# Clearing a layer's semaphores inside the next layer, and rotating the key tiles of the second query half, in a six-layer network on eight cores

## The chip, the cores and the metric

The kernel runs on the 8 cores of one Trainium2 chip, each core with its own copy of the program and its own share of the tokens; the cores exchange nothing. The metric is the device time of the slowest core, in microseconds, and a time shown is the median of several runs. The engines are PE (TensorE: matmuls, with PEld for weight loads), DVE (VectorE), ACT (ScalarE), POOL (GpSimd) and SP (SyncE, which here issues DMAs and clears semaphores).

## The reference

Six residual layers on x of shape (2, 1024, 256): x = x + layer(layernorm(x)), the ffn layers with a factor 0.5.

```python
x = x + 0.5 * L0_ffn(layernorm(x))      # mixture of 8 SwiGLU experts, top 2, and a shared one
x = x + L0_attn(layernorm(x))           # softmax attention, 16 heads, 4 key heads, head size 16
x = x + 0.5 * L0_ffn(layernorm(x))
x = x + 0.5 * L1_ffn(layernorm(x))      # ternary weights
x = x + L1_attn(layernorm(x))           # squared scores, causal
x = x + 0.5 * L1_ffn(layernorm(x))
```

The part that the second half of the change touches is the softmax attention. Its mask is added to the scores and not a cut: every query sees every key, and an earlier key has 1 added to its score.

```python
scores = einsum('btkgd,bskd->bkgts', qg, k) * scale
scores = scores + tril(ones(T, T))
p = softmax(scores, axis=-1)
out = einsum('bkgts,bskd->btkgd', p, v)
```

## The kernel before

Each core computes the first four layers for all 1024 tokens of its batch (8 tiles of 128) and the last two for two tiles of its own. A layer is one or more blocks. In a block every engine has its own instruction list, the lists meet through semaphores, and at the end of a block all five engines wait for one another. A layer (`Core.layer`, L101) gives its semaphores back at its end, by a block of its own in which SP clears them (L106 to L111) while the other engines only meet; then the next layer's first block starts. There are six layers, and so six such clearing blocks, the last one after the output is stored.

The softmax attention (`softmax_attention`, L1216 on) has a main loop of 64 steps r. `ev = r // 8` is one of eight events, a half of the queries (512 columns) with one of four key heads; `st = r % 8` is the key tile of 128 keys. In a step:

- PE makes four score products (`score`, L1376: 128 keys by 512 queries, for four heads), into four banks;
- ACT takes the exponential of two banks at a time (L1499), two instructions a step, into one of two buffers `pt`;
- on the steps that `own` names, POOL multiplies (`mask`, L1636) the 128 columns of each head whose queries are in the same tile as the keys by `mask_factor`, which is the added 1 on the diagonal tile. For all other tile pairs the added 1 comes in by extra rows of the stacked keys and queries (`k_tiles`, `q_tiles`);
- PE multiplies by the values (`pv`, L1389), one step later, since in each step the scores of r come ahead of the PV of r - 1.

A query half has four tiles, so in each event four of the eight steps have a mask: steps 0 to 3 of the events 0 to 3, and steps 4 to 7 of the events 4 to 7. The softmax needs a row maximum per query; these are computed three pairs of heads ahead by PE (L1363) and DVE (L1525, L1528), beside the steps 0 to 51, and put into the query stack by POOL (L1619 to L1629), a DVE transpose (L1543) and DMAs of SP (L1681).

Beside the later steps other work is hung in by hand (`Beside`, by step): at steps 52 to 56 the output projection of the first four token tiles (turn L1707, ACT copy L1714, product L1724, DVE add L1729 and statistics L159), and from step 56 on the layer norm of the next layer for these tiles: DVE's small operations (L415 to L423) at 56, a power on POOL (L428) at 56, DVE's four normalise instructions (L438) at 57, PE's turns (L452) at 58 and 60, ACT's and DVE's copies (L457, L461) behind them. After the loop come the sums' copy (L1464), a turn (L1397) and the last division (L1555, L1558); then a block for the second half of the projection (`attention_out`), and then the second mixture of experts.

Of the kernel before, what the change touches and what calls it, by code (L numbers as in the profile page):

```python
# [7 lines left out]
P = 128  # L8
# [21 lines left out]
NKV = 4  # L30
# [50 lines left out]
class Core:  # L81


    def __init__(self, nc):
        self.nc = nc
        self.stack = ExitStack()
        self.used = []
        self.n = 0

    def sb(self, ctx, name, shape, dt):  # L90
# [2 lines left out]

    def sem(self, name):
        self.n += 1
        handle = self.stack.enter_context(self.nc.semaphore(f"{name}_{self.n}"))
        self.used.append(handle)
        return handle

    @contextmanager  # L100
    def layer(self):  # L101

        outer, self.stack, self.used = self.stack, ExitStack(), []
        with self.stack:
            yield
            with self.nc.Block() as block:  # L106

                @block.sync
                def _(sp):
                    for numbers in runs(handle.num for handle in self.used):  # L110
                        sp.sem_clear(numbers)  # L111

        self.stack = outer


def load_start(k, dram, X, C, L, W, raws):
# [436 lines left out]
def experts(k, X, PS, XH, XL, W, C, stat_done, beside, squared=None, loads=()):  # L553
# [10 lines left out]
    with ExitStack() as ctx:  # L564
# [24 lines left out]
        with nc.Block() as block:  # L589

            @block.sync
            def _(sp):
                for dst, src, loaded in loads:
                    sp.dma_start(dst, src).then_inc(loaded, 16)

# [244 lines left out]
def ternary_ffn(k, X, PS, XH, XL, WQ, C, hs, norm, stat_done, beside, out, NCH, CH):  # L840
# [4 lines left out]
    with ExitStack() as ctx:  # L845
# [25 lines left out]

        with nc.Block() as block:  # L872

            if out is not None:
                @block.sync
                def _(sp):
                    xv = out.rearrange("(i p) d -> p i d", p=P)
                    for n in range(NCH):
                        tiles = slice(n * TPC, (n + 1) * TPC)

                        sp.wait_ge(y_added, TPC * (n + 1))
                        sp.dma_start(xv[:, tiles, :], X[:, tiles, :]).then_inc(k.stored, 16)
                    sp.wait_ge(k.stored, 16 * NCH)
# [332 lines left out]
def softmax_attention(k, PS, C, L, dram, X, XT, norm, rope, QS, KS, VA, PP, O, WQ, squares, out, beside, constant_rows):  # L1216
# [16 lines left out]
    with ExitStack() as ctx:  # L1233
# [48 lines left out]
        PO = PS[:, 6, :]  # L1282
        V = PS[:, 6, :]
        norm.banks = (PS[:, 7, :], PS[:, 6, :])
        own = [r % ST // TPC == r // ST // NKV for r in range(STEPS)]

        def stacks_done(eng, last):

# [16 lines left out]
        with nc.Block() as block:  # L1305

            @block.tensor
            def _(pe):
# [56 lines left out]
                def score(r, g):  # L1365
                    ev, st = r // ST, r % ST
                    half, unit, e = ev // NKV, ev % NKV, g % 2
                    if r:
                        pe.wait_ge(exp_done, 2 * (r - 1) + g // 2 + 1)
                    p = ev * GRP // 2 + g // 2  # L1370
                    if st == 0:
                        pe.wait_ge(mrow[p % 2], 128 * (p // 2 + 1))
                        if unit == 0:
                            pe.wait_ge(constant_rows["q", half], 32)
                    rows = slice(HALF * e, HALF * e + KROWS)
                    pe.matmul(PS[:, g, :], KS[rows, unit, st * P:(st + 1) * P], QS[rows, p, :],  # L1376
                              start=True, stop=True).then_inc(score_ready, 1)

                def pv(r):
# [6 lines left out]
                    if st == 0 and ev:  # L1386
                        pe.wait_ge(os_ready, ev)
                    for g in range(GRP):
                        mm = pe.matmul(PO[32 * g:32 * g + 32, :], VA[:, ev % NKV, st, :], PT[:, r % 2, g, :],  # L1389
                                       start=(st == 0), stop=True, skip_group_check=True)  # L1390
                    mm.then_inc(pv_done, 1)

# [262 lines left out]

            @block.sync
            def _(sp):
                sp.dma_start(bo[:, :], dram["bo"]).then_inc(bias_loaded, 16)
                sp.dma_start(out.Wo[:, :, :], dram["wo"]).then_inc(out.loaded, 16)
                stacks_done(sp, KEYS_STACKED - 1)  # L1660
# [149 lines left out]
def feature_project(k, PS, L, XT, norm, QX, KT, VA, spare):  # L1810
# [14 lines left out]
    with ExitStack() as ctx:  # L1825
# [13 lines left out]
        SD = k.sb(ctx, "deviation", [GR, 2, CH], F32)  # L1839
        RS = spare[0:GR, 0:2 * CH].rearrange("p (a n) -> p a n", a=2)  # L1840
        with nc.Block() as block:

            @block.gpsimd
            def _(pool):
# [610 lines left out]
```

## Time and profile before

| | |
|---|---|
| median of 3 runs | 666.33 us (665.09 to 666.43) |
| the profiled execution, its own time | 664.98 us |
| its span, slowest core (6) | 663.0 us |
| spans of the eight cores | 659.4 to 663.0 us |
| PE busy | 542.3 us (82%) |
| DVE, ACT, POOL busy | 443.0, 369.4, 195.5 us |
| mean granted TensorE clock, core 6 | 0.928 |

A span runs from a core's first instruction to its last; 2.0 us of the time lie around it. A busy time is what the engine worked, over the whole span, and says nothing of a single stretch. Times in rows are from the start of the span.

### The profile page before, as it was taken

The numbers are of one execution on the slowest core, as the hardware profiler recorded it, in microseconds if no ns is written. First come the engines' busy times: TensorE is split into PE (matmuls) and PEld (weight loads), VectorE is DVE, ScalarE is ACT, GpSimd is POOL, SyncE is SP. The second block draws the span as 40 slices with busy tenths as digits, with TensorE's granted clock in tenths as the row PEclk, the third lists the DMA queues.
The fourth block names the chain that finished last, engine by engine and source line by source line (L and its number), as shares of the span: only waits on it lengthen the run. The fifth ranks groups of instructions, "written<-read, shape, count | busy, mean of one in ns | idle before, by whom it ended". The sixth has DMA issues, their size and how long they took to land. (4 is left out here: it accounts for less than half of the span.)

```text
span 663.0 us, 9513 instructions; the slowest of 8 cores (659.4 to 663.0 us)
## 1 busy us (share of the span) xinstructions
PE 542.3 (82%) x3294; PEld 248.9 (38%) x3310; DVE 443.0 (67%) x934; ACT 369.4 (56%) x564; POOL 195.5 (29%) x207
## 2 busy tenths in 40 slices
PE   0588879778989999999986589889697859899956
PEld 0334445532422222222232335455354535343334
DVE  3479997756669889999831468998676534362234
ACT  0656543336568888888876144533274505377724
POOL 1107775240014532131233000781055540000004
PEclk9699999887979999999999789999899959889979
DMA  8480000000000000000000000000000000000000
GB/s 231 135 261 1 1 0 1 0 25 11 9 1 10 1 2 1 3 0 1 2 1 0 1 1 1 0 1 1 0 1 1 1 1 0 0 17 1 1 1 16
DMA packets 8275, 12.36 MB, mean 19 GB/s; under 512 B 3700, under 2 KB 6324, under 8 KB 7972
## 3 DMA queue, kind: packets, MB, share of 16 engines
q1 hardware_dynamic: 7700, 11.24, 5.6%
q10 hardware_dynamic: 528, 0.52, 0.3%
q8 instruction: 26, 0.43, 0.3%
q14 instruction: 21, 0.17, 0.1%
HBM read 11.43 MB, written 0.26 MB: 18 GB/s over the span
## 5 line engine op out<-in xcount | busy, mean ns | idle before, releaser
L1499 ACT ACTIVATE pt<-banks 128x1024 f32<-128x1024 f32 x128 | 124.2, 1028 | 7.4 <-PE banks L1376 7.4
L1528 DVE TENSOR_REDUCE maxima<-banks 128x1 f32<-128x512 f32 x156 | 100.0, 682 | 12.5 <-PE banks L1363 12.2
L613 PE MATMUL banks<-x_high,w 128*128 128x512 f16 x208 | 81.9, 394 | 5.3 <-DVE moe_s L698 3.5
L613 PE MATMUL banks<-x_low,w 128*128 128x512 f16 x208 | 81.7, 393 | 0.0
L1389 PE MATMUL banks<-pt,v_aug 128*32 128x512 f32 x512 | 69.7, 616 | 9.4 <-POOL pt L1636 7.3
L1363 PE MATMUL banks<-k_stack,q_stack 48*128 48x512 f16 x206 | 67.2, 398 | 5.7 <-DVE o L1558 1.4
L635 PE MATMUL banks<-w,moe_h_halves 128*128 128x256 bf16 x416 | 55.4, 277 | 16.1 <-DVE moe_h_halves L703 13.1
L1376 PE MATMUL banks<-q_stack,k_stack 58*128 58x512 f16 x256 | 65.6, 392 | 0.7 <-ACT pt L1499 0.6
L680 ACT ACTIVATE moe_s<-banks 128x512 f32<-128x512 f32 x52 | 30.7, 595 | 49.7 <-PE banks L613 49.6
L1636 POOL TENSOR_TENSOR pt<-pt,mask_factor 128x512 f32<-128x512 f32 x32 | 40.5, 1265 | 49.0 <-ACT pt L1499 49.0
L635 PEld LDWEIGHTS banks<-w,moe_h_halves 128*128 128x128 f16 x416 | 39.1, 99 | 36.4 <-DVE moe_h_halves L703 22.0
L703 DVE TENSOR_TENSOR moe_h_halves<-moe_h,moe_h_halves 128x512 f16<-128x512 f32 x52 | 51.1, 983 | 1.4 <-ACT moe_h_halves L669 0.8
L669 ACT ACTIVATE moe_h_halves<-moe_h 128x512 f16<-128x512 f32 x52 | 32.6, 627 | 30.4 <-DVE moe_h L711 28.6
L1458 ACT ACTIVATE positive_difference<-banks 128x512 f32<-128x512 f32 x50 | 29.2, 596 | 31.6 <-PE banks L1363 31.4
L698 DVE SCALAR_TENSOR_TENSOR moe_s<-banks,moe_scale,moe_s 128x512 f32<-128x512 f32 x52 | 38.5, 743 | 10.9 <-PE banks L613 6.7
L1363 PEld LDWEIGHTS banks<-k_stack,q_stack 48*128 48x128 f16 x206 | 17.2, 94 | 68.7 <-DVE maxima L1528 25.3
L1525 DVE CUSTOM_DVE_ANT_0 positive_difference<-banks,positive_difference 128x512 f32<-128x512 f32 x50 | 33.7, 684 | 11.5 <-PE banks L1363 11.0
L896 PE MATMUL banks<-x_high,wq_ternary 128*128 128x512 f16 (+1 forms) x96 | 34.0, 365 | 6.5 <-PEq L106 5.3
L711 DVE TENSOR_TENSOR moe_h<-banks,moe_s 128x512 f32<-128x512 f32 x52 | 35.4, 681 | 2.5 <-remote 1.3
L2139 ACT ACTIVATE pt<-banks 128x512 f32<-128x512 f32 x48 | 28.3, 598 | 11.8 <-PE banks L2098 10.8
L896 PE MATMUL banks<-x_low,wq_ternary 128*128 128x512 f16 (+1 forms) x96 | 33.9, 365 | 0.0
L1619 POOL TENSOR_SCALAR max_scaled<-row_maxima 128x8 f32<-128x8 f32 x16 | 3.7, 233 | 100.2 <-DVE row_maxima L1536 99.9
(324 smaller groups left out, 960.0 us busy)
## 6 DMA issues: line engine op xcount, KB each, us to landing
w<-in_w SPq DMA_DIRECT2D x3, 832.0 KB, 9.8
w_gate_up<-in_w_gate_up SPq DMA_DIRECT2D x1, 2048.0 KB, 11.1
q_stack<-max_rows SPq DMA_DIRECT2D x128, 0.5 KB
w_proj<-in_w_proj SPq DMA_DIRECT2D x1, 1024.0 KB, 14.2
x<-in_x SPq DMA_DIRECT2D x1, 512.0 KB, 7.5
x<-in_x ACTq DMA_DIRECT2D x1, 512.0 KB, 8.7
wqk<-in_wqk SPq DMA_DIRECT2D x1, 512.0 KB, 10.6
copies<-in_copies SPq DMA_DIRECT2D x1, 512.0 KB, 5.9
```

The costliest lines, as they stand in the source:

```text
L613: mm = pe.matmul(PS[:, bank, :], w[:, d, cols], src[:, d, n * CH:(n + 1) * CH], start=(d == 0 and q == 0), stop=(d == 1 and q == 1))
L635: mm = pe.matmul(Y[:, j, :], HP[:, b, part, j * P:(j + 1) * P], W["w2"][:, c, :], start=(c == 0 and part == 0 and j % 2 == 0), stop=(c == ...
L698: dve.scalar_tensor_tensor(out=S[:, b, :], in0=PS[:, 2 + s % 2, :], scalar=hs.scale[:, c:c + 1], in1=S[:, b, :], op0=ALU.mult, op1=ALU.mul ...
L703: dve.tensor_tensor(HP[:, s % 2, 1, :], H[:, s % 2, :], HP[:, s % 2, 0, :], ALU.subtract).then_inc(halves_ready, 1)
L711: dve.tensor_tensor(H[:, s % 2, :], PS[:, 4, :], S[:, s % RING, :], ALU.mult).then_inc(h_ready, 1)
L896: mm = pe.matmul(PS[:, bank, 0:CH], GU[:, d, cols_at(off + c * P, P)], src[:, d, n * CH:(n + 1) * CH], start=(d == 0 and q == 0), stop=(d ...
L1363: pe.matmul(take("max", a), QS[rows, p, j * P:(j + 1) * P], keys, start=True, stop=True).then_inc(a_ready, 1)
L1376: pe.matmul(PS[:, g, :], KS[rows, unit, st * P:(st + 1) * P], QS[rows, p, :], start=True, stop=True).then_inc(score_ready, 1)
L1389: mm = pe.matmul(PO[32 * g:32 * g + 32, :], VA[:, ev % NKV, st, :], PT[:, r % 2, g, :], start=(st == 0), stop=True, skip_group_check=True)
L1499: act.activation(PT[:, r % 2, heads, :], PS[:, heads, :], ACT.Exp).then_inc(exp_done, 1)
L1528: dve.tensor_reduce(M[:, p, cols_at(TPC * e + j, 1), half], PS[:, RING["max", a][0], :], X_AX, ALU.max).then_inc(max_done, 1)
L1636: pool.tensor_tensor(probs, probs, factor[:, :].unsqueeze(1).broadcast_to([P, GRP, P]), ALU.mult).then_inc(masked, 1)
```

## The change

It has two parts. First, the clearing block at the end of a layer is gone. A layer's semaphores stay taken until the layer behind it has ended, and are cleared by SP at the start of that layer, in the first block that has a list for SP (`clear_retired`). The last layer's semaphores are not cleared by the program.

```diff
-        with self.stack:
-            yield
-            with self.nc.Block() as block:
-
-                @block.sync
-                def _(sp):
-                    for numbers in runs(handle.num for handle in self.used):
-                        sp.sem_clear(numbers)
-
-        self.stack = outer
+        semaphores, self.semaphores = self.semaphores, ExitStack()
+        with self.stack:
+            yield
+        assert not self.retired
+        self.held.close()
+        self.held, self.retired, self.used = self.semaphores, self.used, []
+        self.stack, self.semaphores = outer, semaphores
+
+    def clear_retired(self, sp):
+        for numbers in runs(handle.num for handle in self.retired):
+            sp.sem_clear(numbers)
+        self.retired = []
```

`clear_retired(sp)` is the first thing on SP in `experts`, `ternary_ffn`, `feature_project` and `softmax_attention`.

Second, the events 4 to 7 take the key tiles in another order: 4, 5, 6, 7, 0, 1, 2, 3. So the tiles that need the mask come first in these events too.

```diff
-        own = [r % ST // TPC == r // ST // NKV for r in range(STEPS)]
+        own = [r % ST < TPC for r in range(STEPS)]
+
+        def key_tile(r):
+            return (r + TPC * (r // ST // NKV)) % ST
...
-                    pe.matmul(PS[:, g, :], KS[rows, unit, st * P:(st + 1) * P], QS[rows, p, :],
+                    pe.matmul(PS[:, g, :], KS[rows, unit, key_tile(r) * P:(key_tile(r) + 1) * P], QS[rows, p, :],
...
-                        mm = pe.matmul(PO[32 * g:32 * g + 32, :], VA[:, ev % NKV, st, :], PT[:, r % 2, g, :],
+                        mm = pe.matmul(PO[32 * g:32 * g + 32, :], VA[:, ev % NKV, key_tile(r), :], PT[:, r % 2, g, :],
```

Lines of the changed kernel have other numbers: the mask L1636 is L1651 there, PV L1389 is L1404, scores L1376 are L1391, turns of the norm L452 are L457, its power L428 is L433.

On SP, from the end of the softmax attention to the second mixture of experts (L1305 ends the attention's block, L111 is a clear, L106 the clearing block's end), before:

```order
L1681 DMA q_stack<-max_rows 2x4x32 x7
L1305 UNCONDITIONAL_BRANCH
L108 UNCONDITIONAL_BRANCH [waits barrier_Pool_Activation_PE_DVE_SP_release]
L111 ISA
L106 UNCONDITIONAL_BRANCH
L591 UNCONDITIONAL_BRANCH [waits barrier_Pool_Activation_PE_DVE_SP_release]
```

and now:

```order
L1697 DMA q_stack<-max_rows 2x4x32 x7
L1320 UNCONDITIONAL_BRANCH
L596 UNCONDITIONAL_BRANCH [waits barrier_Pool_Activation_PE_DVE_SP_release]
L117 ISA
L594 UNCONDITIONAL_BRANCH
```

The clear has moved behind the branch into the next layer's block, and one wait for all engines is gone.

On POOL, in the events 6 and 7 to the end of the loop's block, before (the first three rows are the last max rows, L428 is the next layer's norm):

```order
L1619 TENSOR_SCALAR max_scaled<-row_maxima 128x8 [waits row_max_296]
L1627 CAST max_parts<-max_scaled 128x4x2 [waits mt_turned_300,rest_step_297]
L1629 TENSOR_TENSOR max_parts<-max_scaled,max_parts 128x4x2 [waits rest_step_297]
L1636 TENSOR_TENSOR pt<-pt,mask_factor 128x4x128 [waits exp_done_304] x4
L428 TENSOR_TENSOR ln_moe_w_115<-ln_moe_w_114,neghalf 128x4 [waits ln_moe_var_ready_118]
L1636 TENSOR_TENSOR pt<-pt,mask_factor 128x4x128 [waits exp_done_304] x4
L1305 UNCONDITIONAL_BRANCH
```

and now:

```order
L1651 TENSOR_TENSOR pt<-pt,mask_factor 128x4x128 [waits exp_done_304] x4
L1634 TENSOR_SCALAR max_scaled<-row_maxima 128x8 [waits row_max_296]
L1642 CAST max_parts<-max_scaled 128x4x2 [waits mt_turned_300,rest_step_297]
L1644 TENSOR_TENSOR max_parts<-max_scaled,max_parts 128x4x2 [waits rest_step_297]
L1651 TENSOR_TENSOR pt<-pt,mask_factor 128x4x128 [waits exp_done_304]
L433 TENSOR_TENSOR ln_moe_w_115<-ln_moe_w_114,neghalf 128x4 [waits ln_moe_var_ready_118]
L1651 TENSOR_TENSOR pt<-pt,mask_factor 128x4x128 [waits exp_done_304] x3
L1320 UNCONDITIONAL_BRANCH
```

Event 6's four masks have moved ahead of the last max rows, and of event 7's four one stands ahead of the norm's power and three behind it, where all four stood far behind it.

On PE, steps 59 to 61 of event 7 (each PV is four rows, the first with the wait; `masked` is POOL's mask), before:

```order
L1397 MATMUL banks<-identf,o_sums 128x128 x3
L1376 MATMUL banks<-q_stack,k_stack 128x512 [waits exp_done_304,norm_done_311,max_done_289]
L1376 MATMUL banks<-q_stack,k_stack 128x512 [waits exp_done_304] x3
L1389 MATMUL banks<-pt,v_aug 32x512 [waits exp_done_304]
L1389 MATMUL banks<-pt,v_aug 32x512 x3
L452 MATMUL banks<-identf,ln_ffn_xn 128x128 [waits ln_moe_hi_ready_122,ln_moe_xn_ready_120,ln_moe_lo_ready_123,norm_done_311,max_done_289]
L452 MATMUL banks<-identf,ln_ffn_xn 128x128 x3
L1376 MATMUL banks<-q_stack,k_stack 128x512 [waits exp_done_304] x4
L1389 MATMUL banks<-pt,v_aug 32x512 [waits masked_306,exp_done_304]
L1389 MATMUL banks<-pt,v_aug 32x512 x3
```

and now:

```order
L1412 MATMUL banks<-identf,o_sums 128x128 x3
L1391 MATMUL banks<-q_stack,k_stack 128x512 [waits exp_done_304,norm_done_311,max_done_289]
L1391 MATMUL banks<-q_stack,k_stack 128x512 [waits exp_done_304] x3
L1404 MATMUL banks<-pt,v_aug 32x512 [waits masked_306,exp_done_304]
L1404 MATMUL banks<-pt,v_aug 32x512 x3
L457 MATMUL banks<-identf,ln_ffn_xn 128x128 [waits ln_moe_hi_ready_122,ln_moe_xn_ready_120,ln_moe_lo_ready_123,norm_done_311,max_done_289]
L457 MATMUL banks<-identf,ln_ffn_xn 128x128 x3
L1391 MATMUL banks<-q_stack,k_stack 128x512 [waits exp_done_304] x4
L1404 MATMUL banks<-pt,v_aug 32x512 [waits exp_done_304]
L1404 MATMUL banks<-pt,v_aug 32x512 x3
```

The order of PE's instructions is the same; the wait for the mask has moved from the PV of step 60 to that of step 59, ahead of the norm's second turn.

## Rows read from the trace of the kernel before

**Rows 1.** Stretches: length, busy us and count by engine, granted clock, DMA share, GB/s.

```profile
190.90:365.50 174.60, 156.34 (x1037) 40.08 (x1033) 131.93 (x272) 141.87 (x168) 57.98 (x80) 0.98 0.01 2
```

**Rows 2.** Timeline at three seams: start, length, engine, line, [idle before <-releaser].

```profile
136.90 0.17 DVE L415 TENSOR_TENSOR ln_softmax_w<-token_stats 128x4 f32<-128x4 f32 x1 [0.67 <-PEq L106]
...
365.07 0.42 DVE L1558 TENSOR_TENSOR o<-banks,rden 128x256 f32<-128x256 f32 x1
365.81 0.85 PE L1707 MATMUL banks<-identf,o 128*128 128x128 f32 x6 [1.17 <-PEq L1305]
...
379.54 0.69 DVE L461 TENSOR_TENSOR x_low<-banks,x_high 128x512 f16<-128x512 f32 x1 [0.16 <-ACT x_high L457]
381.23 0.21 PE L305 MATMUL banks<-gate_parts,x_high 128*128 128x24 bf16 x2 [2.36 <-PEq L106]
```

**Rows 3.** Stretches of eight and of four steps, columns as in rows 1.

```profile
213.45:234.45 21.00, 19.43 (x134) 4.82 (x132) 18.71 (x39) 17.86 (x23) 10.35 (x15) 1.00 0.01 1
276.44:297.45 21.01, 19.43 (x134) 4.75 (x132) 19.22 (x38) 17.85 (x23) 6.10 (x10) 1.00 0.01 1
213.45:224.67 11.22, 9.91 (x69) 2.55 (x68) 9.52 (x21) 9.12 (x13) 5.50 (x7) 1.00 0.00 0
318.57:329.02 10.45, 9.69 (x66) 2.31 (x65) 9.18 (x20) 8.62 (x11) 0.71 (x4) 1.00 0.02 4
329.02:341.35 12.33, 10.66 (x70) 4.30 (x68) 2.92 (x9) 8.99 (x13) 5.71 (x7) 1.00 0.00 0
```

**Rows 4.** Waits in 329.02:341.35: us in total, times, longest.

```profile
PE banks L1389 <- POOL pt L1636: 1.5, 2, 1.0
```

**Rows 5.** Timeline of PE, from step 51 to the loop's end.

```profile
327.98 0.66 PE L1397 MATMUL banks<-identf,o_sums 128*128 128x128 f32 x4 [0.41 <-DVE maxima L1528]
348.20 0.63 PE L452 MATMUL banks<-identf,ln_ffn_xn 128*128 128x128 f32 x4 [0.88 <-DVE ln_ffn_xn L438]
351.67 1.06 PE L1389 MATMUL banks<-pt,v_aug 128*32 128x512 f32 x8
...
362.15 1.06 PE L1389 MATMUL banks<-pt,v_aug 128*32 128x512 f32 x8 [1.45 <-POOL pt L1636]
```

**Rows 6.** The last block's end on SP: ns min/median/max, first and last start.

```profile
L872 SPq EVENT_SEMAPHORE  x1: 17/17/17, 662.5 to 662.5; - x1
```

**Rows 7.** Timeline of ACT in event 7.

```profile
343.94 3.77 ACT L1499 ACTIVATE pt<-banks 128x1024 f32<-128x1024 f32 x4 [0.17 <-PE banks L1376]
349.35 3.92 ACT L1499 ACTIVATE pt<-banks 128x1024 f32<-128x1024 f32 x4
353.85 1.94 ACT L1499 ACTIVATE pt<-banks 128x1024 f32<-128x1024 f32 x2
356.21 1.94 ACT L1499 ACTIVATE pt<-banks 128x1024 f32<-128x1024 f32 x2 [0.43 <-PE banks L1376]
358.73 1.94 ACT L1499 ACTIVATE pt<-banks 128x1024 f32<-128x1024 f32 x2 [0.58 <-PE banks L1376]
```

**Rows 8.** Timeline of POOL in event 7.

```profile
345.51 1.05 POOL L428 TENSOR_TENSOR ln_moe_w<-ln_moe_w,neghalf 128x4 f32<-128x4 f32 x1 [4.24 <-DVE ln_moe_w L423]
360.74 1.26 POOL L1636 TENSOR_TENSOR pt<-pt,mask_factor 128x512 f32<-128x512 f32 x1 [1.25 <-ACT pt L1499]
```

**Rows 9.** Normalise L438 on DVE, timelines and the line's group (ns min/median/max).

```profile
346.67 1.38 DVE L438 TENSOR_SCALAR ln_ffn_xn<-x,ln_moe_w,ln_moe_w 128x256 f32<-128x256 f32 x4 [1.23 <-POOL ln_moe_w L428]
...
483.60 1.42 POOL L967 TENSOR_TENSOR ff_ss<-ff_ss,ff_sq 128x512 f32<-128x512 f32 x1
483.81 2.33 DVE L438 TENSOR_SCALAR ln_ffn_xn<-x,ln_ffn_w,ln_ffn_w 128x256 f32<-128x256 f32 x4
...
L438 DVE TENSOR_SCALAR ln_ffn_xn<-x,ln_ffn_w,ln_ffn_w x8: 399/403/1361, 457.8 to 485.7; 128x256 f32<-128x256 f32 x8
```

**Rows 10.** Two stretches: core 6, then core 4; columns as in rows 1.

```profile
351.33:365.57 14.24, 8.47 (x62) 2.30 (x62) 2.40 (x5) 8.84 (x10) 5.05 (x4) 1.00 0.00 0
356.00:366.00 10.00, 6.73 (x25) 4.14 (x26) 1.08 (x3) 1.75 (x4) 1.16 (x1) 0.56 0.00 0
```

More of the change, by code:

```diff
@@ L86, in __init__ @@
         self.stack = ExitStack()
-        self.used = []
+        self.used, self.retired = [], []
+        self.held, self.semaphores = ExitStack(), ExitStack()
         self.n = 0
@@ L95, in sem @@
         self.n += 1
-        handle = self.stack.enter_context(self.nc.semaphore(f"{name}_{self.n}"))
+        handle = self.semaphores.enter_context(self.nc.semaphore(f"{name}_{self.n}"))
         self.used.append(handle)
@@ L592, in _ @@
             def _(sp):
+                k.clear_retired(sp)
                 for dst, src, loaded in loads:
@@ L872, in ternary_ffn, with _ @@
         with nc.Block() as block:
+            if out is None:
+                @block.sync
+                def _(sp):
+                    k.clear_retired(sp)
             if out is not None:
@@ L876, in _ @@
                 def _(sp):
+                    k.clear_retired(sp)
                     xv = out.rearrange("(i p) d -> p i d", p=P)
@@ L1657, in _ @@
             def _(sp):
+                k.clear_retired(sp)
                 sp.dma_start(bo[:, :], dram["bo"]).then_inc(bias_loaded, 16)
@@ L1841, in feature_project, with _ @@
         with nc.Block() as block:
+            @block.sync
+            def _(sp):
+                k.clear_retired(sp)
             @block.gpsimd
```

## The prediction

> **What bounds the kernel now.** I first cut the span into its layers. The largest stretch is the main loop of the softmax attention, 174.6 us in which PE is busy for 156, ACT for 142 and DVE for 132 [rows 1]: three engines near their limit, POOL at a third. No other stretch is touched by the second part of the change; the first part touches the seams between layers. So I read the seams next, then the loop.
>
> At a seam every engine waits for every other one. Where one block simply follows another, the last DVE instruction ends at 365.49 (365.07 + 0.42) and PE starts at 365.81: 0.32 us [rows 2]. Where a layer ends there are two such meetings, with the clearing block between them, and the gap is wider: DVE stands 0.67 before the softmax layer, and before the second MoE it is 1.00 from DVE's end at 380.23 (379.54 + 0.69) to PE's start at 381.23 [rows 2].
>
> The loop has 64 steps, eight to an event (one half of the queries with one key head). A step is four scores on PE, two exponentials on ACT, on half of the steps a mask on POOL, and the PV products on PE. The stretches below are cut at the first exponential of a step. While key maxima run beside the steps (steps 0 to 51), an event lasts 21.00 with its masked steps first (213.45:234.45) and 21.01 with them last (276.44:297.45) [rows 3]: DVE and PE have as much to do either way, and the reader is to see that the mask is covered there. From step 52 the maxima are gone, and PE stands for POOL: 1.5 us in two waits in steps 52 to 55 [rows 4], and 1.45 before the PV of the last step, at 362.15 [rows 5].
>
> **The change part by part.** *The clears.* Six clearing blocks go, five between layers and one after the output. What remains of a seam is one meeting of the engines and, beside the next layer's work, the clear itself on SP, which has nothing urgent there. Over the plain seam's 0.32, the two gaps above hold 0.35 and 0.68. The three other seams I take at the smaller, 0.35. Five seams: 0.35 + 0.68 + 3 x 0.35 = 2.1. At the end the meeting after the output is over at 662.5 [rows 6] and the span ends at 663.0; what lies between is the clearing block, 0.4 or 0.5, of which I take 0.4. Together **-2.5**. From below, the five seams could be worth nothing, if something else holds the next layer's first instruction; nothing in these gaps shows such a thing, so I keep 2.5.
>
> *Events 4 and 5* (steps 32 to 47): masked steps first instead of last, 21.00 against 21.01: **0**.
>
> *Event 6.* Steps 52 to 55 lose their masks, and with them PE's two waits, 1.5 [rows 4]. Each of these steps has, besides scores and PV, an output projection on PE, so PE is what the step waits for and the 1.5 is saved in full. Steps 48 to 51 get masks, with maxima beside them. The nearest rows: four masked steps at the start of an event last 11.22, event 6's unmasked ones 10.45 [rows 3], so the cost is at most 0.77. At the end of these steps PE stands 0.41 for DVE's last maxima at 327.98 [rows 5], and had no other work: part of a delay of PE disappears there. I take half, +0.4: **-1.1**, between -1.5 and -0.7.
>
> *Event 7* is harder, because the layer norm of the next layer runs in it. Its steps 60 to 63 lose their masks. Now the exponentials of steps 61, 62 and 63 start at 353.85, 356.21 and 358.73, so the first two take 2.36 and 2.52; those of steps 59 and 60, which wait for no mask, run back to back, 3.92 for four, 1.96 a step [rows 7]. That saves 0.4 + 0.56. The last PV starts at 362.15 [rows 5]; without a mask it can follow the last exponential, which ends at 358.73 + 1.94 = 360.67, so at 360.8: 1.35. In all -2.3.
>
> Against it stand the masks of steps 56 to 59. POOL takes them in order with the norm's power (1.05 us from 345.51 [rows 8]). The mask of step 57 finds its exponentials done at about 345.9 (343.94, the first of four in [rows 7], and 1.94 for two), but stands behind that power, from 346.6 to 347.9 (a mask takes 1.26 [rows 8]). Behind it on PE: the PV of step 57, then the turn of the normalised tile (L452), which now starts at 348.20 [rows 5], and behind that the scores of step 59, for which ACT waits. PV takes 1.0 before the turn can go: 347.9 + 0.15 + 1.0 = 349.05, 0.85 later.
>
> There is a second way to the same turn. DVE's four normalise instructions (L438) start at 346.67, just behind the start of that mask, and take 1.38 [rows 9]. Of the eight that the ffn's norm has, one took 1361 ns instead of about 400: the first of the four from 483.81, while POOL's L967 (both inputs in SBUF, like the mask's) ran from 483.60 for 1.42 [rows 9]; it ended 0.15 behind it. So the four would begin at 347.9 and end at about 349.3, and the turn go at 349.4: 1.2 later instead of 0.85. I take **+1.2**. The Trainium skill ("SBUF — State Buffer", section "Who interferes with whom") says that VectorE and GpSimd share one pair of SBUF ports under an exclusive lock, and that the one that comes second is blocked for the whole instruction. This speaks against the change; the row agrees with it, at 0.95 us over the usual 0.4. By the row one instruction is late and the sum is the one above; by the rule any of the four can be blocked for a whole mask, which is the second rival below.
>
> The mask of step 59 holds its PV. A PV with no mask starts 0.4 after its exponentials (351.67 [rows 5], the two of step 59 ending at 349.35 + 1.94 = 351.29), with a mask it needs 1.26 + 0.2: about 1.1 later. Behind it on PE is the second turn (L452), behind that the scores of step 61: **+1.1**. The masks of 56 and 58 I cost at nothing: the first delays the first scores of step 58, while the turn behind them has 0.9 to spare (it waits for DVE), the second is over when PE, late already, comes to its PV. Event 7: 1.2 + 1.1 - 2.3 = **0**. Bounds: from -1.45 (no lock, step 59 hidden) to +2.2 (the normalise caught by a second mask, +1.3, and only the last PV's 1.4 gained).
>
> The max rows of the last event are stored by DMAs that SP issues from DVE's transposes at steps 49 to 52; four masks put these back by what the steps are late, 0.4 to 0.8, and they are 0.3 to 0.5 us earlier by the seams. I cost them at nothing. SP's other new instruction, a clear ahead of its loads, comes earlier than it did.
>
> **Sum.** -2.5 + 0 - 1.1 + 0 = **-3.6 us**. The profiled execution took 664.98, which gives 661.4; it lies 1.35 under the median of the runs, 666.33, and on that median the forecast is **662.7**. A difference under 0.2% (1.3 us) is about what a measurement of this kernel can't tell from none.
>
> **The rivals.** *Event 7 pays too.* Nothing catches the normalise and step 59's mask is hidden: -1.45 more, **661.2**. For it: POOL is idle from 346.6 to 353 now. Against: the turn waits for the normalise already, so there is no slack at 348.2.
>
> *The normalise is caught twice.* If the mask of step 58 gets in between the four L438, they end another 1.3 later, and with them the turn: **664.0**. For it: the one row where the two met. Against: the exponentials of step 58 end after 348.3, when the DVE should be among its four, and it may hold POOL off instead. By the rule of the Trainium skill cited above, only the order of the two starts decides it.
>
> *The seams were not the wait.* If the next layer's first instruction is held by something that ran beside the clearing block, the five seams give nothing: 662.7 + 2.2 = **664.9**. For it: in one seam POOL's part took twice as long as elsewhere (0.68 over plain). Against: in the other gap and at the end the extra is the same, 0.35 to 0.4, whatever follows.
>
> *Slower: TensorE's clock.* Core 6 has the full granted clock, 2.4 GHz, to the end of the loop, while core 4, which does the same work, has 0.56 of it in 356 to 366 [rows 10]: mostly the lower level, after steps in which PE stood for masks. If event 7's new waits (PE idle before 349 and before the second turn) make the clock fall at the start of step 60 on all slow cores, PE's work of the last stretch, 8.47 us in 351.33:365.57 [rows 10], is done at the lower level and takes twice as long: up to +8.5, **671.2**. It decides from +4.9 on. Against: PE is as busy there as in the steps ahead of it, and the masks that made it stand at the end are gone.
>
> **How the numbers follow.** Forecast 0.50, event 7 pays 0.20, caught twice 0.15, seams hidden 0.10, clock 0.05. The first three are faster by over 0.2%, the fourth in half of its cases, so faster 0.88, same 0.07, slower 0.05. Cases 1 to 4 reach from 661.2 to 664.9 on the median; the runs shown lie up to 1.35 under it, so the range goes from 660.0 to 665.2.
>
> **What the profile after would show.** Six clearing blocks fewer, and seams at about 0.3 to 0.5; if a seam is still 0.7, the first part is wrong there. Events 4 and 5 at 21.0. Steps 52 to 55 at about 10.8 instead of 12.33 [rows 3], with no wait of PE for POOL. The first L452 turn about 1.2 later relative to its step 56, with an L438 that lasts over 1 us; the PV of step 63 straight behind its exponentials. It would make me wrong if the masks of 48 to 51 cost more than 0.8, or if the clock of the slow cores falls in event 7.

## The result, and the profile after

The changed kernel takes 659.71 us (658.81 to 660.47, 4 runs) against 665.71 (664.93 to 666.43, 4 runs): ratio 0.991, interval 0.989 to 0.9929, so 6.0 us less. The forecast was 662.7, the range 660.0 to 665.2: the direction was right, the gain larger than forecast, and the time lies 0.3 under the range. The profiled execution fell from 664.98 to 659.93, its span from 663.0 (core 6) to 658.1 (core 5). In the three later sittings some executions, of the kernel before too (7 of 17, 17 of 23 and 15 of 17), have two or more cores some 10 us longer, with TensorE at its lower level through the squared attention in the traces that show it, and these are left out of the times, differences and means below.

The time is that of the slowest core and so follows a few stretches of one core. The mean over the cores of all runs is steadier: 661.2 to 661.5 for the kernel before in the three later sittings, 653.8 for the changed one, about 7.4 less.

The spread over the cores grew: spans were 659.4 to 663.0 before and are 651.4 to 658.1 now. That is the first sign that something other than the edits moved.

First the seams, in the timeline of the changed kernel, answering to [rows 2], and the last block's end on SP, answering to [rows 6]:

```profile
136.05 0.17 DVE L420 TENSOR_TENSOR ln_softmax_w<-token_stats 128x4 f32<-128x4 f32 x1 [0.32 <-PEq L594]
...
377.28 0.69 DVE L466 TENSOR_TENSOR x_low<-banks,x_high 128x512 f16<-128x512 f32 x1 [0.16 <-ACT x_high L462]
...
378.29 0.21 PE L310 MATMUL banks<-gate_parts,x_high 128*128 128x24 bf16 x2 [1.68 <-PEq L1767]
```

```profile
L878 SPq EVENT_SEMAPHORE  x2: 17/17/17, 530.1 to 658.1; - x2
```

DVE stands 0.32 ahead of the softmax layer, and between DVE's end at 377.97 (377.28 + 0.69) and PE's start at 378.29 there are 0.32: both are the plain seam now. The span ends with the last block's meeting, at 658.1.

Then the loop: the stretches of the changed kernel, cut at the first exponential of a step, answering to [rows 1, 3] (length, busy us and count of PE, PEld, DVE, ACT, POOL, granted clock). They are the loop, events 4 and 5, the two halves of event 6, and event 7 with what follows to the block's end:

```profile
191.22:365.03 173.81, 156.40 (x1037) 40.44 (x1033) 132.61 (x272) 141.86 (x168) 57.95 (x80) 0.98 0.01 2
276.74:297.73 20.99, 19.42 (x134) 4.81 (x132) 18.72 (x39) 17.85 (x22) 6.36 (x11) 1.00 0.01 1
297.73:318.72 20.99, 19.42 (x134) 4.81 (x132) 18.72 (x39) 17.86 (x22) 6.37 (x11) 1.00 0.01 1
318.72:329.50 10.78, 9.75 (x67) 2.50 (x65) 9.06 (x19) 8.63 (x11) 5.51 (x7) 1.00 0.02 3
329.50:340.18 10.68, 10.52 (x70) 4.24 (x68) 2.92 (x9) 8.99 (x13) 0.65 (x3) 1.00 0.00 0
340.18:365.03 24.85, 17.23 (x122) 5.01 (x120) 7.95 (x20) 17.46 (x21) 6.08 (x5) 1.00 0.00 1
```

Event 7 alone is longer, and in the same stretch of the kernel before DVE is busy for less with as many instructions:

```profile
341.35:365.65 24.30, 17.05 (x122) 4.99 (x120) 6.05 (x20) 17.46 (x21) 6.10 (x5) 1.00 0.00 1
```

DVE's extra 1.90 us have one source. The timelines of the changed kernel in event 7, DVE and POOL first, then PE and ACT, answering to [rows 5, 7 to 9], and then the group of the four normalise instructions (ns min/median/max):

```profile
345.50 3.27 DVE L443 TENSOR_SCALAR ln_ffn_xn<-x,ln_moe_w,ln_moe_w 128x256 f32<-128x256 f32 x4 [1.23 <-POOL ln_moe_w L433]
...
344.35 1.05 POOL L433 TENSOR_TENSOR ln_moe_w<-ln_moe_w,neghalf 128x4 f32<-128x4 f32 x1 [0.89 <-DVE ln_moe_w L428]
345.37 1.26 POOL L1651 TENSOR_TENSOR pt<-pt,mask_factor 128x512 f32<-128x512 f32 x1
347.03 1.27 POOL L1651 TENSOR_TENSOR pt<-pt,mask_factor 128x512 f32<-128x512 f32 x1 [0.41 <-ACT pt L1514]
...
346.77 1.06 PE L1404 MATMUL banks<-pt,v_aug 128*32 128x512 f32 x8 [1.61 <-POOL pt L1651]
348.92 0.63 PE L457 MATMUL banks<-identf,ln_ffn_xn 128*128 128x128 f32 x4 [1.08 <-DVE ln_ffn_xn L443]
...
353.50 1.06 PE L1404 MATMUL banks<-pt,v_aug 128*32 128x512 f32 x8 [1.04 <-POOL pt L1651]
...
361.53 1.06 PE L1404 MATMUL banks<-pt,v_aug 128*32 128x512 f32 x8 [0.64 <-ACT pt L1514]
...
345.02 1.94 ACT L1514 ACTIVATE pt<-banks 128x1024 f32<-128x1024 f32 x2 [0.31 <-PE banks L1391]
349.58 0.60 ACT L462 ACTIVATE x_high<-banks 128x512 f16<-128x512 f32 x1 [2.63 <-PE banks L457]
```

```profile
L443 DVE TENSOR_SCALAR ln_ffn_xn<-x,ln_moe_w,ln_moe_w x4: 401/837/1431, 345.5 to 348.4; 128x256 f32<-128x256 f32 x4
```

The four normalise instructions take 3.27 instead of 1.38: two masks of POOL lie over them, one from 345.37, one from 347.03, and twice one of the four is long (1273 and 1431 ns). The first of these two starts 0.14 behind its mask; the second, at 347.020, is recorded 13 ns ahead of its mask at 347.033, and still it is DVE that takes longer, while the mask takes its usual 1.27. The turn waits for them (1.08), ACT waits for the turn (2.63). The last PV no longer waits for POOL but for its exponentials.

So far 2.5 us of seams and 0.93 of the loop (174.74 from 190.91 to 365.65, against 173.81). The other 1.4 lie in stretches that the diff does not touch. Stretches cut at the meetings, first core 6 of the kernel before, then core 5 of the changed one: the softmax layer ahead of the loop, `attention_out`, the second mixture of experts, the ternary layer, the first two stretches of the squared attention, its own `attention_out`, the last layer:

```profile
136.74:190.91 54.17, 48.22 (x174) 18.14 (x175) 34.17 (x91) 28.81 (x52) 8.72 (x14) 0.89 0.05 14
365.65:380.39 14.74, 8.36 (x32) 6.52 (x32) 6.58 (x21) 2.51 (x6) 1.01 (x1) 0.77 0.00 1
381.07:474.77 93.70, 81.34 (x518) 45.96 (x526) 81.04 (x158) 40.75 (x68) 31.44 (x26) 0.97 0.00 1
475.10:533.30 58.20, 48.24 (x288) 28.27 (x288) 36.19 (x74) 30.09 (x52) 26.87 (x20) 0.95 0.00 1
544.51:579.60 35.09, 31.20 (x80) 15.10 (x80) 13.36 (x14) 14.89 (x25) 0.00 (x0) 0.84 0.00 0
579.60:592.10 12.50, 11.45 (x48) 5.62 (x48) 9.40 (x14) 8.84 (x16) 0.00 (x0) 0.78 0.00 0
634.08:642.93 8.85, 3.71 (x16) 2.57 (x16) 3.86 (x15) 1.43 (x4) 0.70 (x1) 0.82 0.01 2
643.27:662.49 19.22, 13.37 (x100) 10.28 (x100) 8.35 (x19) 9.99 (x25) 6.67 (x9) 0.86 0.04 14
```

```profile
135.89:191.22 55.33, 49.36 (x174) 18.60 (x175) 34.38 (x91) 28.82 (x52) 8.72 (x14) 0.87 0.07 13
365.03:378.13 13.10, 6.73 (x32) 5.34 (x32) 6.58 (x21) 2.51 (x6) 1.01 (x1) 0.84 0.01 1
378.13:471.81 93.68, 82.02 (x526) 45.92 (x526) 81.05 (x158) 40.75 (x68) 31.43 (x26) 0.97 0.00 1
471.81:530.03 58.22, 48.24 (x288) 28.31 (x288) 36.20 (x74) 30.09 (x52) 26.89 (x20) 0.95 0.00 1
540.80:574.51 33.71, 29.81 (x80) 14.61 (x80) 13.36 (x14) 14.89 (x25) 0.00 (x0) 0.89 0.00 0
574.51:586.16 11.65, 10.60 (x48) 5.18 (x48) 9.40 (x14) 8.73 (x16) 0.00 (x0) 0.85 0.00 0
628.14:638.19 10.05, 4.91 (x16) 3.21 (x16) 3.86 (x15) 1.43 (x4) 0.69 (x1) 0.59 0.00 0
638.19:658.04 19.85, 14.18 (x100) 10.86 (x100) 8.51 (x19) 10.00 (x25) 6.36 (x9) 0.84 0.04 14
```

The window bounds show the seams: before, 0.33 to 0.68 lie between the end of one stretch and the start of the next; after, one ends where the next begins. The lengths show the rest. `attention_out` runs the same 32 matmuls, and PE is busy for 6.73 instead of 8.36: the 1.63 is its whole gain, 1.64. The granted clock (the mean of TensorE's levels, 1.00 for 2.4 GHz and 0.50 for 1.2 GHz) went from 0.77 to 0.84. The squared attention's two stretches give 1.38 and 0.85 in the same way; the two behind it cost 1.20 and 0.63, the one ahead of the loop 1.16. The first layer, which no edit reaches, was 0.5 shorter; PE's busy time does not explain that (94.23 before, 94.52 now), and over the cores of the changed kernel alone this layer takes 133.8 to 137.3.

### The profile page after: what moved, and what is told of

It is laid out like the page before. It is cut to its first block and busy times, and to the rows that moved or that the text cites. A ratio compares the mean times of both kernels' runs of the same rounds, so it can differ in the third digit from the quotient of the medians.

```text
span 658.1 us, 9457 instructions; the slowest of 8 cores (651.4 to 658.1 us)
## 1 busy us (share of the span) xinstructions
PE 541.4 (82%) x3310; PEld 247.1 (38%) x3310; DVE 444.1 (67%) x934; ACT 369.3 (56%) x564; POOL 195.2 (30%) x207
## 5 line engine op out<-in xcount | busy, mean ns | idle before, releaser
L1404 PE MATMUL banks<-pt,v_aug 128*32 128x512 f32 x512 | 69.7, 616 | 8.5 <-POOL pt L1651 5.6
L1391 PE MATMUL banks<-q_stack,k_stack 58*128 58x512 f16 x256 | 65.8, 392 | 1.0 <-ACT pt L1514 0.8
L1651 POOL TENSOR_TENSOR pt<-pt,mask_factor 128x512 f32<-128x512 f32 x32 | 40.5, 1265 | 53.8 <-ACT pt L1514 53.8
L979 POOL TENSOR_TENSOR ff_ss<-ff_ss,ff_sq 128x512 f32<-128x512 f32 (+1 forms) x21 | 26.2, 1249 | 22.6 <-ACT ff_sq L951 22.4
## 6 DMA issues: line engine op xcount, KB each, us to landing
w_proj<-in_w_proj SPq DMA_DIRECT2D x1, 1024.0 KB, 14.8
```

The lines of the kernel that those rows point to most:

```text
L1391: pe.matmul(PS[:, g, :], KS[rows, unit, key_tile(r) * P:(key_tile(r) + 1) * P], QS[rows, p, :], start=True, stop=True).then_inc(score_read ...
L1404: mm = pe.matmul(PO[32 * g:32 * g + 32, :], VA[:, ev % NKV, key_tile(r), :], PT[:, r % 2, g, :], start=(st == 0), stop=True, skip_group_ch ...
L1651: pool.tensor_tensor(probs, probs, factor[:, :].unsqueeze(1).broadcast_to([P, GRP, P]), ALU.mult).then_inc(masked, 1)
```

## The experiments

Theory 1: the gain beyond the sum is TensorE's granted clock, and each stretch of it hangs on what PE waits for just ahead of it, so each part of the change has its own share. Rival: the meetings, or the loop, are worth more than I counted. After the first four runs I put theory 2 in the place of theory 1: the clock's share depends on when a stretch starts, not on what the change does to it. Times and differences are against the kernel before in the same sitting: 666.1 us in the first four runs, 665.8 in the next three, 666.2 (two executions only) in the last two.

**The clears alone** (`e1_clears_only`): the changed kernel with the old order.

```diff
-        own = [r % ST < TPC for r in range(STEPS)]
+        own = [r % ST // TPC == r // ST // NKV for r in range(STEPS)]
...
-            return (r + TPC * (r // ST // NKV)) % ST
+            return r % ST
```

> Only the clears move; the order of the key tiles is that of the kernel before. Theory 1 (the gain beyond the sum of the parts is TensorE's granted clock, and each stretch of it hangs on what PE waits for just ahead of it): the six meetings give 2.5 us, the block behind the loop (attention_out) stays at 14.7 us on the slowest cores because the waits ahead of it are still there, and the first two stretches of the squared attention come down from 47.6 to about 45.4 us there, of which half is given back by the last layer; in all about 662.3 against 665.7. Rival (the meetings are simply worth more than I counted): about 661, with seams shorter by more than 0.35 to 0.7 us each and no difference in the granted clock.

Measured: 660.4 (659.0 to 661.2, 4 of 6 runs), 5.7 less than before, and 5.0 less on the mean over the cores. `attention_out` and the ternary layer on its slowest core:

```profile
366.66:381.41 14.75, 8.37 (x32) 6.54 (x32) 6.58 (x21) 2.52 (x6) 1.01 (x1) 0.77 0.00 1
475.10:531.64 56.54, 46.56 (x288) 27.91 (x288) 36.21 (x74) 30.15 (x52) 26.85 (x20) 0.97 0.00 1
```

The time is that of the rival, its mechanism is not. The seams are those of the changed kernel (here too one stretch ends where the next begins), `attention_out` kept its 14.75 and the squared attention's two stretches came to 33.30 and 12.15, as expected; but the ternary layer is 1.66 shorter, with 1.68 less busy time of PE, which neither theory had.

**The order alone** (`e2_order_only`), on the kernel before:

```diff
-        own = [r % ST // TPC == r // ST // NKV for r in range(STEPS)]
+        own = [r % ST < TPC for r in range(STEPS)]
+
+        def key_tile(r):
+            return (r + TPC * (r // ST // NKV)) % ST
```

with `key_tile(r)` in the scores and the PV.

> Only the order of the key tiles changes; the clearing blocks stay. Theory 1: the loop gives 1.0 us (event 6 -1.3, event 7 +0.5, events 4 and 5 -0.15), and since PE no longer stands before its last PV, attention_out falls from 14.7 to 13.1 us on the slowest cores: about 663.1 against 665.7, the squared attention as before. Rival (the clock in attention_out has nothing to do with the order): the loop's 1.0 alone, 664.7, attention_out at 14.7.

Measured: 663.28 (662.3 to 664.6, 12 runs), 2.8 less than before. The time is the one expected, though the squared attention's two stretches, 34.81 and 12.31 on its slowest core against 35.08 and 12.50 on core 6 before, did not stay quite as they were, and the reason given for `attention_out` fails in the next experiment. On its slowest core, the same two stretches:

```profile
366.20:379.30 13.10, 6.72 (x32) 5.33 (x32) 6.58 (x21) 2.52 (x6) 1.01 (x1) 0.84 0.00 1
473.99:532.08 58.09, 48.11 (x288) 28.22 (x288) 36.22 (x74) 30.14 (x52) 26.87 (x20) 0.94 0.00 1
```

On the slowest core the parts taken alone give 5.7 and 2.8 us, together 6.0; on the mean over the cores they give 5.0 and 2.9, together 7.4, so there they nearly add up. The rows of the slowest cores show one place where the sum is not reached: the clears alone shorten the ternary layer (14.75 + 56.54 = 71.29), the order alone shortens `attention_out` (13.10 + 58.09 = 71.19), and both together have one of the two (13.10 + 58.22 = 71.32).

**Event 7 as before** (`e3_event7_as_before`): the new order in events 4 to 6 only.

```diff
-        own = [r % ST < TPC for r in range(STEPS)]
+        own = [r % ST < TPC if r < STEPS - ST else r % ST >= TPC for r in range(STEPS)]
...
-            return (r + TPC * (r // ST // NKV)) % ST
+            return (r + TPC * (r // ST // NKV)) % ST if r < STEPS - ST else r % ST
```

> The change, but event 7 takes its key tiles in the old order, masks in steps 60 to 63. Theory 1: the normalise meets no mask, so the event with the last PV takes 24.3 us as before instead of 24.9 (-0.55), but PE stands 1.45 us before its last PV and attention_out goes back from 13.1 to 14.7 us: about 1.1 us slower than the changed kernel, 660.8. Rival (attention_out is faster for another reason): 0.5 us faster than the changed kernel, 659.2.

Measured: 657.52 (656.2 to 658.3, 6 runs), 8.5 less than before, and so below both figures expected. All four normalise instructions are back at 0.41. But theory 1 falls. `attention_out` and the ternary layer, core 1 and then core 7 of this one program:

```profile
364.51:377.62 13.11, 6.72 (x32) 5.33 (x32) 6.58 (x21) 2.52 (x6) 1.01 (x1) 0.86 0.00 1
471.31:529.75 58.44, 48.42 (x288) 28.24 (x288) 36.65 (x74) 30.14 (x52) 27.17 (x20) 0.95 0.00 1
```

```profile
359.63:374.38 14.75, 8.37 (x32) 6.53 (x32) 6.58 (x21) 2.51 (x6) 1.01 (x1) 0.77 0.00 1
468.06:524.60 56.54, 46.56 (x288) 27.88 (x288) 37.32 (x74) 30.10 (x52) 26.33 (x20) 0.97 0.00 1
```

The wait before the last PV stands on both, and both lengths of `attention_out` are there. Same instructions, same waits, two lengths: cores 0, 1, 2 and 5, which come to the loop 54 to 55 us after the seam ahead of the layer, have 13.11 and 58.4 to 58.5; the other four, which come after 51 to 52, have 14.6 to 14.8 and 56.5. So within one program the two lengths go with the time at which a core comes to the loop, and the wait before the last PV does not decide between them. The divide is not the same in each program (in the changed kernel cores 4 and 7 come after 51.4 and have 13.1, core 1 after 51.7 has 14.5), and between programs the order still counts: with the old order in all events (the kernel before, the clears alone, three and seven meetings more) none of 32 profiled cores has 13.1, whenever it comes; they have 14.4 to 15.0.

**The norm two steps later** (`e4_norm_at_58`).

```diff
-        next_norm.place(beside, 0, free + TPC, apart=1)
+        next_norm.place(beside, 0, free + TPC + 2, apart=1)
```

> The change, with the next layer's norm hung in two steps later (small operations and power at step 58, normalise at 59, turns at 60 and 62). If what made event 7 dear is that the masks of steps 57 and 58 block the four normalise instructions and the norm's power holds up the mask of step 57, then steps 56 to 59 fall from 11.9 to about 9.6 us, steps 60 to 63 get two turns and stay near 7.0, and the kernel is some 2.5 us faster than the changed one: about 657.2. Rival (the mask of step 59 now meets the normalise and the turns stand in the way of the last scores): no gain, 659.5 or more.

Measured: 657.55 (657.1 to 657.7, 6 runs), 8.5 less than before. Event 7 takes 23.3 us (338.20 to 361.46 on core 1), and so on all eight cores, instead of 24.85. A mask reaches 0.16 into the first normalise, but all four stay at 0.41. I had expected 22.4: steps 56 to 59 last 10.31 and not 9.6.

**Three and seven meetings more** (`e5_before_3_meetings`, `e6_before_7_meetings` on the kernel before, `e7_after_3_meetings` on the changed one), ahead of the ternary layer:

```diff
         for_squared.place(beside, 0, FC + 1)
+        for _ in range(3):
+            with nc.Block() as block:
+
+                @block.sync
+                def _(sp):
+                    pass
```

> The kernel before, with three more meetings of all engines between the second mixture of experts and the ternary layer: waits are added and nothing is taken away. A meeting costs 0.35 us in the trace, so the seam grows by 1.0 us. Theory 2 (the gain beyond the sum is TensorE's granted clock, and how often it falls in the ternary layer and in the squared attention depends on where these stretches start, not on what the change does to them): the ternary stretch leaves its 58.55 us by something else than the 1.0, and the first two stretches of the squared attention their 47.6 or 45.4, by up to 2 us in either direction; in all between 665 and 669. Rival (each stretch has its time, and meetings add up): 666.5 + 1.0 = 667.5, ternary at 59.6, squared attention as before.

Measured: 665.4 (663.8 to 666.4, 11 of 12 runs): 1.0 us of waits was added and the time did not rise by it. On the 665.8 (664.7 to 666.3) of this sitting the rival would have 666.8, and the mean over the cores is 661.3 with and without the meetings. Its slowest core, the ternary layer, the squared attention's second stretch and the last layer:

```profile
477.14:535.10 57.96, 47.98 (x288) 28.23 (x288) 36.21 (x74) 30.09 (x52) 26.91 (x20) 0.94 0.00 1
581.03:593.32 12.29, 11.24 (x48) 5.55 (x48) 9.40 (x14) 8.77 (x16) 0.00 (x0) 0.79 0.00 0
644.50:663.22 18.72, 13.09 (x100) 10.30 (x100) 7.95 (x19) 9.89 (x25) 6.50 (x9) 0.86 0.04 14
```

Against core 6 of before they are 0.24, 0.21 and 0.50 shorter, and the squared attention's first stretch 0.31 (34.78): 1.26 given back for the 1.0 added.

> The same with seven more meetings at that place: the seam grows by 2.4 us. Theory 2: the ternary stretch falls to 56.5 beside the added 2.4, as where the clears alone were moved, and the squared attention's first two to 45.4: the time is no higher than before, about 665, with 2.4 us of waits added. Rival: 666.5 + 2.4 = 668.9.

Measured: 678.2, but cores 2 and 3 are at 674.6 to 676.5 in each of the six runs, and cores 2 to 7 in the profiled one, where they have the squared attention's first stretch at about 37, so the slowest core says nothing here. Cores 0 and 1 of the profiled execution have the ternary layer at 59.0 and 59.1, not 56.5, and from the meetings to the end of the span 187.7, as without them (187.5 to 187.9): theory 2's number missed. The cores of the six runs that are not longer have a mean of 663.7, which is 2.4 more, and 2.4 was added. Here the meetings add up, as the rival has it.

> The changed kernel with three meetings more at that place, 1.0 us. Theory 2: the stretches behind it do not stay as they are but for the 1.0; by up to 2 us in either direction, 659 to 663. Rival: 659.7 + 1.0 = 660.7, with the ternary stretch at 59.2 and the squared attention at 45.4, as in the changed kernel.

Measured: 661.2 (660.3 to 661.5, 9 of 13 runs). On the slowest core (4) every stretch stayed within 0.5 of the changed kernel's and the meetings added up, as the rival has it; on cores 3, 5 and 7 the squared attention went to 35.0 and 12.5, as theory 2 allows. The slowest core decides nothing, but the mean over the cores does: 656.7, which is 2.9 more than the changed kernel's 653.8 (in the first sitting and again in the last), for 1.0 added. From the meetings to the end of the span, in code that no edit touches, PE is busy for 153.5 us on the mean of the eight profiled cores, against 151.4 without the meetings; in the kernel before the same three meetings brought it from 153.4 to 152.4. The same edit adds to one program and gives back in the other, so each stretch does not have a time of its own.

**Masks on every other step of event 7** (`e8_alternate`), and the changed kernel again (`e9_after_again`), unaltered:

```diff
-        own = [r % ST < TPC for r in range(STEPS)]
+        own = [r % ST < TPC if r < STEPS - ST else r % 2 == 0 for r in range(STEPS)]
 
         def key_tile(r):
+            if r >= STEPS - ST:
+                return r % ST // 2 + TPC * (r % 2 == 0)
             return (r + TPC * (r // ST // NKV)) % ST
...
-                    q = r % TPC
+                    q = key_tile(r) % TPC
```

> The change, but in event 7 the masked key tiles stand at steps 56, 58, 60 and 62 instead of 56 to 59. By what the changed kernel's rows show, the norm's power and normalise then meet no mask (the next one comes after step 58's exponentials), and the last step has no mask: steps 56 to 59 about 10.4 us, 60 to 62 about 7.0, the rest 5.6, 23.0 in all against 24.9 (and 23.3 with the norm two steps later): about 657.5 against 659.7 if nothing else moves. Rival: the mask of step 58 meets the normalise after all, as in the changed kernel, and event 7 stays at 24 or more.

Measured: 657.0 (654.0 to 659.6, 5 of 6 runs). Core 3, stretches (event 7 to the block's end, `attention_out`, the ternary layer), then event 7 of core 5, one of the two slowest, and then the timeline of DVE's normalise and POOL's next mask on core 3:

```profile
334.78:357.76 22.98, 16.84 (x122) 5.17 (x120) 6.06 (x20) 17.37 (x21) 6.11 (x5) 1.00 0.00 1
357.76:370.87 13.11, 6.73 (x32) 5.33 (x32) 6.57 (x21) 2.51 (x6) 1.01 (x1) 0.86 0.01 1
464.55:521.09 56.54, 46.56 (x288) 27.89 (x288) 36.22 (x74) 30.10 (x52) 26.88 (x20) 0.97 0.00 1
```

```profile
334.90:359.55 24.65, 18.51 (x122) 5.35 (x120) 6.06 (x20) 17.38 (x21) 6.11 (x5) 0.93 0.00 1
```

```profile
340.11 1.38 DVE L443 TENSOR_SCALAR ln_ffn_xn<-x,ln_moe_w,ln_moe_w 128x256 f32<-128x256 f32 x4 [1.23 <-POOL ln_moe_w L433]
...
341.64 1.27 POOL L1653 TENSOR_TENSOR pt<-pt,mask_factor 128x512 f32<-128x512 f32 x1 [1.64 <-ACT pt L1516]
```

The normalise ends at 341.49, before the mask begins, and event 7 takes 22.98, as expected (23.0), on core 3 and five others; on cores 1 and 5 it takes about 24.7, with the granted clock at 0.93 and PE busy for 18.51 instead of 16.84 on core 5. On core 3 both short lengths stand together, 13.11 and 56.54: that the one excludes the other, as the first experiments suggested, is no law.

> The changed kernel itself, once more, beside the one above. Theory 2 (TensorE's granted clock, core by core, decides how long the block behind the loop, the ternary layer and the squared attention take): the stretches behind the loop take the same few lengths as in the first profile (13.1 or 14.5, 58.2 to 58.6, 33.7 or 33.9 us), but not on the same cores; a core that gains 1.6 us in the block behind the loop has the longer ternary layer, when the kernel with the clears alone (14.75 and 56.5) is laid beside it. Rival (a part of the program sets each length): every core has the length it had.

Measured: 656.0, 659.5 and 660.0 (3 of 12 runs), 653.8 on the mean over the cores, as in the first sitting. `attention_out` and the ternary layer show the lengths of the first profile, 13.1 or 14.5 and 58.2 to 58.5, but the cores with 13.1 are 0, 1, 4, 6 and 7, where they were 0, 2, 4, 5 and 7.

## Why the prediction was wrong, step by step

- **The clears, -2.5: right.** The six gaps in the kernel before are 0.35, 0.68, 0.33, 0.45, 0.34 and 0.4 at the end: 2.55. The 0.45, at 533 us, is what DVE stands there more than now (0.77 against 0.32); the others are the bounds of the stretches. The rival without these gains adds 2.2 where the sum has 2.1 for the five seams. All are gone, and where the clock stayed as it was nothing took their place: the second mixture of experts is 93.70 and 93.68, the ternary layer 58.20 and 58.22.
- **Events 4 and 5, 0: nearly.** 41.98 together, 0.15 less: event 5 took 21.12 with its masks last, event 4 the 21.01 of [rows 3].
- **Event 6, -1.1: right.** Steps 48 to 51 cost 0.33 (taken 0.4, from 10.45 [rows 3] to 10.78), steps 52 to 55 gave 1.65 (12.33 to 10.68, expected about 10.8), 1.3 in all.
- **Event 7, 0: mis-sized.** It cost 0.55. From step 56's first exponential to the first turn there were 6.85 us (341.35 to 348.20 [rows 5]) and are now 8.74 (340.18 to 348.92): 1.89 later, where I took 1.2. From the turn to the block's end it is 1.34 less (17.45, now 16.11), where I had 1.1 - 2.3 = -1.2. The term that failed is the turn: the second rival, the normalise caught twice, is what happened, and the 1.89 is what the four took more (3.27 - 1.38). I had held two things against it, and both were wrong: that the exponentials of step 58 end after 348.3 (they end at 346.96, 345.02 + 1.94, so the mask of step 58 starts among the four), and that DVE may hold POOL off (it was DVE that waited). The Trainium skill ("SBUF — State Buffer", section "Who interferes with whom") has the port pair as an exclusive lock that blocks the loser for a whole instruction; the rows agree, with two of four instructions long, at up to 1.43 us beside a mask of 1.27. It also has the order of the starts decide who waits; the second long instruction, recorded 13 ns ahead of its mask, does not show that. The runs in which no mask begins during the normalise (event 7 as before, the norm two steps later, every other step) have all four at 0.41.
- **The sum, -3.6: this is where the forecast of the time went wrong.** The terms measured come to -2.55 - 0.93 = -3.5, and yet the profiled execution lost 5.05 and the median 6.0. The step assumed that every stretch that the diff does not touch keeps its length. On the slowest cores `attention_out`, the squared attention and what lies behind changed by -1.64, -1.38, -0.85, +1.20 and +0.63, the stretch ahead of the loop by +1.16, the first layer by -0.5, together -1.4, with equal counts of matmuls in all but the first layer, and, but for that layer, with PE's busy time changed by nearly the same amounts. That is the granted clock. I had looked at the clock only as a loss in event 7. There it did fall on five of the eight cores (before, in steps 60 to 63, on three); core 4, steps 56 to 59, 14.31 instead of 11.88 on core 5:

```profile
335.33:349.64 14.31, 10.98 (x62) 3.41 (x60) 5.76 (x16) 8.81 (x12) 6.08 (x5) 0.79 0.00 1
```

These cores are not the slowest, so it did not show in the time. The remaining 0.95 between 5.05 and 6.0 is the choice of base: the profiled execution before was 0.7 under its median, the one after 0.2 over its own. And 0.6 of the 3.0 by which the time lies under the forecast is the base of that: it was made on a median of 666.33, and with a fourth run the kernel before has 665.71, on which the same -3.6 gives 662.1.
- **The range** ended at 660.0, below the best rival by no more than the spread of the runs, and so had no room for a clock that moves the other way.

What is shown and what is not: that the excess is TensorE's clock is shown by busy time at equal counts. That an untouched stretch has no fixed length of its own is shown by one program having both lengths (event 7 as before) and by three meetings that cost nothing in the kernel before and 2.9 in the changed one. The parts of the change are not without influence: 13.1 stands only in programs with the new order in some events. What about a stretch's start decides it was not settled, and stays open: the one length that I derived for it in advance (56.5 with seven meetings) missed. The Trainium skill ("TensorE: Matmul & The Clock Gate", Part 1) says that one kernel can show a different count of slow matmuls from run to run, by where the gate's phase stands at its start. The two lengths in one program are of this kind (13.11 and 14.75 for the same 32 matmuls), though between cores of one execution and far behind the kernel's start.

Two versions are better than the changed kernel where its event 7 is concerned: the norm two steps later takes 23.3 there on all eight cores, masks on every other step 23.0 on six and 24.7 on two, against 24.85 now (more on the five cores where the clock falls) and 24.30 before. Their times are 657.55 and 657.0, against 659.7 in the first sitting and 656.0 to 660.0 in the last for the changed kernel; on the mean over the cores they are 651.7 and 650.9 against 653.8.

## What to carry to other kernels

Work moved ahead on GpSimd should be laid against VectorE's instructions with SBUF operands in that stretch, one start against the next: two masks over four short instructions cost more than the mask's own wait. A sum over the edited stretches gives the mechanism well; where TensorE's clock falls at seams, each untouched stretch bound by PE needs a margin of one to two microseconds of its own, in both directions. Look at all cores and their mean, and not at the slowest core alone, which can hide that two parts add up. After a run, compare stretch by stretch with PE's busy time at equal instruction counts before giving a gain to the edit.

## What the runs showed of the hardware

A meeting of all engines with nothing in it costs 0.33 us (three of them 0.99). Adding 1.0 us of meetings left the time as it was in one kernel (661.3 on the mean over the cores, before and after) and made it 2.9 us longer in another (653.8 to 656.7). The same 32 matmuls of `attention_out` kept PE busy for 6.7 or 8.4 us, the same 288 of the ternary layer for 46.6 or 48.2, without a difference in the program.
